# The fourth row tile's split before the norms, and the first two row tiles turned together and multiplied by halves of W

### What does this kernel compute?

```python
Wh = jnp.matmul(h, W)
Wh = Wh.reshape(B, N, H, F).transpose(0, 2, 1, 3)
Wh1 = jnp.matmul(Wh, a[:, :, :F, :])
Wh2 = jnp.matmul(Wh, a[:, :, F:, :])
e = jax.nn.leaky_relu(Wh1 + Wh2, negative_slope=ALPHA)
mask = (adj == 0)[:, None, :, :]
att = jax.nn.softmax(jnp.where(mask, NEG_INF, e), axis=-1) * adj_weight[:, None, :, :]
h_prime = jnp.matmul(att, Wh).transpose(0, 2, 1, 3).reshape(B, N, H * F)
out = jax.nn.elu(h_prime)
# x = layernorm(x + out)      (adj_weight is adj)
```

### What was edited?

On TensorE, the transposes of tiles 0 and 1 both come first, and in batch 0 the two tiles take turns: half 0 of W for tile 0 and tile 1, then half 1 for both. SyncE issues the load of tile 1 before W. On ScalarE and VectorE, `split_x` of tile 3 moves in front of the norms (and on ScalarE the planes of the next batch), and ahead of the split of product tile 1; the planes of tile 3 go behind the two adjacency reads, the planes of the next batch's tile 0 go behind the exponentials; the next batch's tile 0 is split ahead of product tile 2. On VectorE, `coefs` comes before the join of tile 2, and the join of tile 3 after two `scale`s and an `elu`. SyncE's turn of the next batch's tile 2 comes before two stores and two loads.

```diff
--- before.py
+++ after.py
@@ -274,24 +274,24 @@
                     store_y(b - 1, 1)
                 if after > 0:
                     turn_x(b + 1, 1)
+                load_next_x(b, 0, before)
+                load_next_x(b, 1, before)
+                if after > 1:
+                    load_next_stage(b + 2, 0, 4 * b + 5)
+                if after > 0:
+                    turn_x(b + 1, 2)
                 if before > 0:
                     store_y(b - 1, 2)
                     store_y(b - 1, 3)
-                load_next_x(b, 0, before)
-                load_next_x(b, 1, before)
                 load_next_x(b, 2, before)
                 load_next_x(b, 3, before)
-                if after > 1:
-                    load_next_stage(b + 2, 0, 4 * b + 5)
-                if after > 0:
-                    turn_x(b + 1, 2)
 
             load_stage(0, 0)
+            load_stage(0, 1)
             for c in range(C):
                 for k in range(K):
                     sp.dma_start(w_stage(k, c), w_rows[k][:, cols(c)]).then_inc(w_in[c][k], 16)
                 if c == 0:
-                    load_stage(0, 1)
                     load_adj(0, 0)
                     load_adj(0, 1)
             sp.dma_start(p_sb[:, :, :].rearrange("p s d -> p (s d)"),
@@ -409,6 +409,25 @@
                                       x_stage[:, t, k * P:(k + 1) * P], ident[:, :])
                 mm.then_inc(xT_turned, 1)
 
+            def wh_half(t, c, w_arrives):
+                for k in range(K):
+                    if w_arrives:
+                        pe.wait_ge(w_lo_done, K * c + k + 1)
+                    for i, (xs, ws) in enumerate(((xT_hi, w_hi), (xT_hi, w_lo), (xT_lo, w_hi))):
+                        mm = pe.matmul(pairs[:, WH_PAIR[t], cols(c)], xs[:, t % 2, k, :], ws[:, k, cols(c)],
+                                       start=(k == 0 and i == 0), stop=(k == K - 1 and i == 2))
+                return mm
+
+            def first_wh_tiles():
+
+                for c in range(C):
+                    for t in range(2):
+                        if c == 0:
+                            pe.wait_ge(xT_lo_done, t + 1)
+                        mm = wh_half(t, c, t == 0)
+                        if c == C - 1:
+                            mm.then_inc(wh_summed, 1)
+
             def wh_tile(b, t, before):
                 n = 4 * b + t
 
@@ -419,15 +438,7 @@
                     else:
                         pe.wait_ge(v_done, n - T + 1)
                 for c in range(C):
-                    bank = pairs[:, WH_PAIR[t], cols(c)]
-                    for k in range(K):
-                        if before == 0 and t == 0:
-                            pe.wait_ge(w_lo_done, K * c + k + 1)
-                        for i, (xs, ws) in enumerate(((xT_hi, w_hi), (xT_hi, w_lo), (xT_lo, w_hi))):
-                            mm = pe.matmul(bank, xs[:, t % 2, k, :], ws[:, k, cols(c)],
-                                           start=(k == 0 and i == 0), stop=(k == K - 1 and i == 2))
-                    if before == 0 and t == 0 and c == 0:
-                        turn_x(1)
+                    mm = wh_half(t, c, False)
                 mm.then_inc(wh_summed, 1)
 
             def agg_tile(b, t):
@@ -449,15 +460,19 @@
                 mm.then_inc(agg_summed, 1)
 
             def batch(b, s, before, after):
-                wh_tile(b, 0, before)
-                if before > 0:
+                if before > 0:
+                    wh_tile(b, 0, before)
                     for t in range(T):
                         agg_tile(b - 1, t)
-                for t in range(1, T):
-                    wh_tile(b, t, before)
+                    wh_tile(b, 1, before)
+                else:
+                    first_wh_tiles()
+                wh_tile(b, 2, before)
+                wh_tile(b, 3, before)
 
             pe.wait_ge(consts, 6)
             turn_x(0)
+            turn_x(1)
             whole_loop(pe, batch)
             for t in range(T):
                 agg_tile(B - 1, t)
@@ -577,14 +592,12 @@
                 if before > 0:
                     split_wh(p, 3, before - 1, WH_PAIR[3])
                     split_x(b, 1, False)
-                part_planes(b, 3, before)
                 read_adj(b, s, 0, before)
                 read_adj(b, s, 1, before)
                 if before > 0:
                     raise_powers(p)
+                part_planes(b, 3, before)
                 split_x(b, 2, False)
-                if after > 0:
-                    part_planes(b + 1, 0, 1)
                 if before > 0:
                     exp_v(p, 0, before - 1)
                     exp_v(p, 1, before - 1)
@@ -592,26 +605,29 @@
                 split_wh(b, 0, before, WH_PAIR[0])
                 if before > 0:
                     exp_v(p, 3, before - 1)
+                if after > 0:
+                    part_planes(b + 1, 0, 1)
                 keep_adj(b, s, 0, before)
                 read_adj(b, s, 2, before)
                 keep_adj(b, s, 1, before)
                 read_adj(b, s, 3, before)
-                if after > 0:
-                    part_planes(b + 1, 1, 1)
+                split_x(b, 3, False)
+                split_wh(b, 1, before, WH_PAIR[1])
                 if before > 0:
                     norm(p, 0)
                     norm(p, 1)
-                split_wh(b, 1, before, WH_PAIR[1])
-                split_x(b, 3, False)
+                if after > 0:
+                    part_planes(b + 1, 1, 1)
                 keep_adj(b, s, 2, before)
+                if after > 0:
+                    split_x(b + 1, 0, False)
+                split_wh(b, 2, before, WH_PAIR[2])
+                if after > 0:
+                    part_planes(b + 1, 2, 1)
                 if before > 0:
                     norm(p, 2)
                     norm(p, 3)
                 keep_adj(b, s, 3, before)
-                split_wh(b, 2, before, WH_PAIR[2])
-                if after > 0:
-                    split_x(b + 1, 0, False)
-                    part_planes(b + 1, 2, 1)
 
             split_x(0, 0, True)
             for c in range(C):
@@ -770,15 +786,15 @@
                     weigh(p, 3, before - 1, WH_PAIR[3])
                     split_x(b, 1, False)
                     score(p, 3)
+                    coefs(p, 1 - s, before - 1)
                 join(b, 2)
-                if before > 0:
-                    coefs(p, 1 - s, before - 1)
                 split_x(b, 2, False)
-                join(b, 3)
                 if before > 0:
                     scale(p, 0, before - 1, AGG_PAIR[0])
                     scale(p, 1, before - 1, AGG_PAIR[1])
                     elu(p, 0)
+                join(b, 3)
+                if before > 0:
                     scale(p, 2, before - 1, AGG_PAIR[2])
                     elu(p, 1)
                     scale(p, 3, before - 1, AGG_PAIR[3])
@@ -792,25 +808,28 @@
                     row_stats(p, 0, before - 1)
                     row_stats(p, 1, before - 1)
                     wait_for_stats(p, 1, before - 1)
-                    row_stats(p, 2, before - 1)
+                split_x(b, 3, False)
+                if before > 0:
                     row_mean(0)
                     row_mean(1)
+                split_wh(b, 1, WH_PAIR[1])
+                if before > 0:
+                    row_stats(p, 2, before - 1)
                     row_stats(p, 3, before - 1)
                     wait_for_stats(p, 3, before - 1)
-                split_wh(b, 1, WH_PAIR[1])
-                split_x(b, 3, False)
+                weigh(b, 1, before, WH_PAIR[1])
                 if before > 0:
                     row_mean(2)
                     row_mean(3)
                 if after > 0:
                     join(b + 1, 0)
-                weigh(b, 1, before, WH_PAIR[1])
                 score(b, 1)
+                if after > 0:
+                    split_x(b + 1, 0, False)
                 split_wh(b, 2, WH_PAIR[2])
-                if after > 0:
-                    split_x(b + 1, 0, False)
+                weigh(b, 2, before, WH_PAIR[2])
+                if after > 0:
                     join(b + 1, 1)
-                weigh(b, 2, before, WH_PAIR[2])
                 score(b, 2)
 
             split_x(0, 0, True)
```

More of the change, by code:

```diff
@@ L276, in batch @@
                     turn_x(b + 1, 1)
-                if before > 0:
-                    store_y(b - 1, 2)
-                    store_y(b - 1, 3)
                 load_next_x(b, 0, before)
                 load_next_x(b, 1, before)
-                load_next_x(b, 2, before)
-                load_next_x(b, 3, before)
                 if after > 1:
@@ L287, in batch @@
                     turn_x(b + 1, 2)
+                if before > 0:
+                    store_y(b - 1, 2)
+                    store_y(b - 1, 3)
+                load_next_x(b, 2, before)
+                load_next_x(b, 3, before)
             load_stage(0, 0)
+            load_stage(0, 1)
             for c in range(C):
```

(6 more changed lines are left out.)

### What does the profiler show before the change?

The page is one execution under the profiler, slowest core; times in us unless marked ns, Lnnn a source line. Parts: engine busy times, 40 slices in busy tenths (PEclk is TensorE's granted clock), DMA queues, the critical chain, the costliest instruction groups (busy, mean ns, idle before and its releaser), DMA issues.

```text
span 1932.6 us, 25176 instructions
## 1 busy us (share of the span) xinstructions
PE 1876.6 (97%) x8210; PEld 1542.6 (80%) x8210; DVE 1402.7 (73%) x1745; ACT 1081.9 (56%) x1327; POOL 496.2 (26%) x715
## 2 busy tenths in 40 slices
PE   7899999999999999999999999999999999999994
PEld 6788888888888888888888888888888888888883
DVE  4667777677776787776777777777767767768775
ACT  4556655556555566555565555655555665556653
POOL 0123322133322233221233212332212332213323
PEclk9999999999999999999999999999999999999997
DMA  7666556755566655557555666655676655665532
GB/s 242 167 185 169 153 160 160 202 172 168 133 171 185 185 168 153 162 160 203 172 172 132 170 179 185 171 159 152 166 198 180 173 135 160 178 193 174 170 78 98
DMA packets 407913, 323.34 MB, mean 167 GB/s; under 512 B 340176, under 2 KB 340176, under 8 KB 407760
## 3 DMA queue, kind: packets, MB, share of 16 engines
q1 hardware_dynamic: 407888, 323.03, 60.2%
HBM read 173.02 MB, written 67.11 MB: 124 GB/s over the span
## 4 chain that ended last, share of the span: by engine, by line
DVE 24%; DMA 18%; issue 15%; ACT 13%; POOL 12%; PE 11%; SPq 5%; DVEq 1%; ACTq 0%; POOLq 0%
DMA turning<-turning 18%; PE pairs L427 8%; DVE p_sb L745 6%; DVE stats L754 5%; POOL x_sb L347 4%; DVE xT_lo L661 4%; POOL rstd L354 3%; SPq L252 3%; ACT p_sb L566 3%; ACT p_sb L568 3%; PE pairs L447 3%; ACT wh_hi L555 3%; POOL var_eps L352 3%; DVE wh_lo L676 2%; DVE x_joined L670 2%
## 5 line engine op out<-in xcount | busy, mean ns | idle before, releaser
L427 PE MATMUL pairs<-w_hi,xT_hi 128*128 128x512 f32 x2048 | 802.9, 392 | 26.7 <-DVE xT_lo L661 20.6
L427 PE MATMUL pairs<-w_lo,xT_hi 128*128 128x512 f32 x2048 | 798.9, 390 | 0.0
L427 PE MATMUL pairs<-w_hi,xT_lo 128*128 128x512 f32 x2048 | 798.6, 390 | 0.0
L347 POOL TENSOR_TENSOR x_sb<-p_sb,x_sb 128x1024 f32<-128x1024 f32 x128 | 308.0, 2406 | 1048.8 <-DVE p_sb L745 1048.8
L427 PEld LDWEIGHTS pairs<-w_hi,xT_hi 128*128 128x128 f32 x2048 | 385.7, 188 | 118.9 <-DVE xT_lo L661 36.4
L427 PEld LDWEIGHTS pairs<-w_hi,xT_lo 128*128 128x128 f32 x2048 | 385.7, 188 | 80.7
L427 PEld LDWEIGHTS pairs<-w_lo,xT_hi 128*128 128x128 f32 x2048 | 385.9, 188 | 79.4
L527 ACT ACTIVATE turning<-x_stage 128x2048 uint16<-128x2048 uint16 x126 | 240.2, 1906 | 363.2 <-DMA turning<-turning 363.2
L447 PE MATMUL pairs<-wh_hi,adjT 128*128 128x512 f32 x1024 | 399.6, 390 | 3.7 <-DVE prod L683 3.5
L447 PE MATMUL pairs<-wh_lo,adjT 128*128 128x512 f32 x1024 | 399.1, 390 | 0.0
L676 DVE TENSOR_TENSOR wh_lo<-pairs,wh_hi 128x1024 fp32r<-128x1024 f32 x128 | 156.1, 1219 | 227.3 <-ACT wh_hi L555 227.3
(11 more groups left out here) (54 smaller groups left out, 983.8 us busy)
## 6 DMA issues: line engine op xcount, KB each, us to landing
x_stage<-in_x SPq DMA_DIRECT2D x128, 512.0 KB, 3.7
x_sb<-in_x SPq DMA_DIRECT2D x128, 512.0 KB, 6.0
out<-x_sb SPq DMA_DIRECT2D x128, 512.0 KB, 2.7
adj_int<-in_adj SPq DMA_DIRECT2D x128, 256.0 KB, 3.3
v_sb<-in_W SPq DMA_DIRECT2D x8, 256.0 KB, 6.7
x_sb<-in_W SPq DMA_DIRECT2D x8, 256.0 KB, 7.3
adjT_b<-adj_b SPq DMA_TRANSPOSE x128, 3.6
turning<-turning SPq DMA_TRANSPOSE x126, 5.0
```

The lines of the kernel that those rows point to most:

```text
L347: pool.tensor_tensor(x_sb[:, t, :], p_sb[:, t % 2, :], x_sb[:, t, :], ALU.add).then_inc(res_done, 1)
L427: mm = pe.matmul(bank, xs[:, t % 2, k, :], ws[:, k, cols(c)], start=(k == 0 and i == 0), stop=(k == K - 1 and i == 2))
```

### How long did it take before?

| | before |
|---|---|
| median of 3 runs | 1933.51 us |
| profiled execution's own time | 1934.65 us |
| its span in the profile | 1932.6 us |
| TensorE busy (8210 matmuls) | 1876.6 us, 97% |
| VectorE busy | 1402.7 us, 73% |
| ScalarE busy | 1081.9 us, 56% |
| GpSimd busy | 496.2 us, 26% |
| mean busy share of the DMA queue | 60.2% |
| granted TensorE clock, mean | 0.993 |

### What happened to the run time?

Run time went down by 1.7%.

The changed kernel takes 1902.13 us (median of 4 runs, 1901.85 to 1902.71) where the kernel before takes 1934.39 us (1930.76 to 1938.58): a ratio of 0.9833, 95% interval 0.9812 to 0.9853, or 32 us less.

What follows compares the result with a forecast made beforehand. The prediction took TensorE, busy 97% of the span, to bound the kernel. It summed 15.7 + 4 + 7.5 = 27 us, less 1 us, so 1933.5 - 26 = 1907.5 us, range 1902 to 1920.

Steps and rivals of the forecast that it cites:

- Nearly all of the 15.7 us of waits goes: TensorE, 120 to 1850 us: nearly all of its 26 waits for x tiles' low parts, 15.7 us, would go.
- About 4 us from the new start: Start of batch 0: 2.97 us wait for W's second half plus 2.6 us slow matmuls, minus 1.6 us, saved.
- the 1.6 us taken off for it: Start of the kernel: loading tile 1 ahead of W would delay the first matmul by an estimated 1.6 us.
- 4.9 + 2.6 us from tile 3 of batch 0: Batch 0, tile 3: the 4.90 us wait and 2.6 us of slow matmuls after it would go, 7.5 us.
- the 13 forecast: After each of two batch 0 waits, some 13 matmuls start 0.43 us apart, not 0.229: about 2.6 us each time.
- The way to the other side: Next batch's tile 0 planes parted later: TensorE waits 1.1 us more in 31 batches, 34 us, about 1941; slower 0.04.
- the 1 us taken off for what stays: Whole sum: 1 us deducted from the 27 us gain for what stays of the waits.

### Why was the prediction right in its direction and cause, and where its terms were off?

**The main cause.** In the batches behind the first, ScalarE did the two norms of the batch before ahead of the high part of x tile 3 and of product tile 1, and the norms waited for GpSimd's factors. Tile 3's low part (VectorE's, which needs the high part) was ready only as or after TensorE wanted it: 15.7 us of waits between 120 and 1850 us. With these two splits alone moved in front of the norms on ScalarE, the kernel took 1912.9 us where the kernel before took 1937.2, and all waits between 120 and 1850 us were gone. With them moved in front of the parting of the next batch's tile 1 into planes as well, it took 1906.7 against 1937.7, which is 28 to 31 of the change's 32 us (31 by these times; 28 by the spans, 1904.2 us against 1900.3 for the whole change). The other moves give the rest: the whole change without its new start took 1903.3 us, and with it 1902.1.

**"Nearly all of the 15.7 us of waits goes": right in mechanism, the term was mis-sized.** All of it went, but it was worth 24.9 us (110 more matmuls in 1730 us at 0.2266 us each), not 15.7. A wait as the profile lists it starts at the end of the last matmul and ends with the start of the next, while matmuls in flow overlap: each lasts 0.39 us and the next starts after 0.227. One interruption of the kernel before shows what is lost (start, duration, wait in brackets):

```profile
644.85 0.39 PE L427 MATMUL pairs<-w_hi,xT_lo 128*128 128x512 f32 x1
645.62 0.50 PE L427 MATMUL pairs<-w_hi,xT_hi 128*128 128x512 f32 x1 [0.39 <-DVE xT_lo L661]
645.96 0.39 PE L427 MATMUL pairs<-w_lo,xT_hi 128*128 128x512 f32 x1
...
647.80 0.39 PE L427 MATMUL pairs<-w_hi,xT_hi 128*128 128x512 f32 x1
```

The first and last row are ten starts apart: 2.95 us, where ten in flow take 2.27. The wait listed as 0.39 us cost 0.68. The 0.29 us on top, for each of the 26 waits listed or of the 29 batches in that stretch (1730 / 58.9), make 7.5 to 8.4 of the 9.2 us by which the term was short. Counted over all matmuls of the stretch before, the time by which each starts later than 0.227 us after the last adds up to 24.9 us, so nothing is left over. (Beside the 26 there was one more wait, of 0.2 us, not for an x tile but for VectorE's scaling of an aggregate; the prediction left it out.)

**"About 4 us from the new start": wrong in its size, and the step that failed is that it took this gain as one that stays.** The start itself did more than forecast. The wait of 2.97 us for W went, and the load of tile 1 ahead of W delayed the first matmul by W by 0.3 us (9.66 against 9.36 us), not by the 1.6 us taken off for it. TensorE was through with tiles 0 and 1 at 33.5 us (35.45 - 1.91), where the kernel before starts tile 2 at 38.98. But with the new start alone the kernel took 1936.8 us against 1937.2: tile 2 then cost a wait of 3.52 us, and tile 3 still one of 6.43, as both are set by the transposes and by ScalarE's list. With the splits reordered, undoing the start cost about 1 us (1903.3 against 1902.1), which the intervals of the ratios do not separate from nothing. I had said that a wait lengthens the run unless something later absorbs it, and did not look at what came later in batch 0.

**"4.9 + 2.6 us from tile 3 of batch 0": right that this wait pays, too large by about a tenth, and its cause was not named.** Batch 0 has no norms. There ScalarE stood at the planes of the next batch's tile 1 until a transpose had landed, with the split of tile 3 behind. With the splits in front of the norms only, the wait stayed (5.97 us); in front of the planes it was 1.70 us and the kernel 6.3 us faster. The slow matmuls after a wait were also fewer than the 13 forecast: in the kernel before 8 started from 54.92 to 58.42 us, in 3.50 us where the flow takes 1.81, so 1.7 us and not 2.6, and the term is 6.6 us and not 7.5. (In three of the other runs 12 or 13 followed the wait for tile 3, which was longer there, 5.83 to 6.43 us.) In the whole change a wait of 2.09 us for tile 3 and one of 1.91 for tile 2 remain. Start and tile 3 together gave 7.7 us (34 matmuls), not 11.5.

**The way to the other side did not come.** The prediction feared that the planes of the next batch's tile 0, parted some 14 us later, would make TensorE wait for that tile in every batch, 34 us in all. They were parted later, by about 12 us counted from the product of tile 3 (612.06 us for a product at 629.3; before, 616.44 for one at 645.6). Yet the low part of that tile is done at 631.7 us (630.47 + 1.23), and TensorE, which multiplies tiles 1, 2 and 3 from 607.52 us on, 10.88 us each, takes it up at about 640.2: 8.5 us of slack, as estimated.

**The sum.** 15.7 + 4 + 7.5 - 1 = 26 us was forecast and 32 measured. One term was 9 us too small, the two of batch 0 together about 4 too large, and the 1 us taken off for what stays was not needed. The errors partly cancelled, and the measured 1902.13 us lies at the very low end of the range, 1902 to 1920. That it lies inside, by 0.13 us, is luck as much as anything; the direction and the cause were foreseen.

### What carries over to other kernels?

Where one engine is nearly always busy, look for its small repeated waits and follow the item it waits for back through every in-order list it crosses; here it stood behind unrelated work on ScalarE directly, and again through VectorE's order, and moving the x tile's split alone gave nothing. Price such a wait by the starts of the instructions around it, or by counting instructions in equal stretches, not by the idle time listed, which here was 15.7 of 24.9 us. And a gain at the start of a pipeline counts only if the next item's supply is early too: work out when the supplier can deliver before adding it to the sum.

### What did the runs show of the hardware?

In flow, these float32r matmuls with 512 columns start 0.2266 us apart, and at the lower clock 0.43 (22.09 to 22.52 us before). The Trainium skill, page "TensorE: Matmul & The Clock Gate", section "Wait — 56ns, not 53.3ns?", gives 426.7 ns for 512 columns cold, that is at the lower clock, with which this trace agrees, and 215.7 ns warm, where this trace has 226.6; the measurement decides here.

The same wait of 3.50 us before the last products was followed by the clock in two ways. Before, the matmuls are slow at once (granted clock 0.50 from 1895.2 to 1898 us); the changed kernel starts six at full pace (0.97 from 1862.2 to 1863.7 us) and is slow only after them (0.50 from 1863.8 to 1866 us). First the kernel before, then the changed one:

```profile
1895.14 0.80 PE L447 MATMUL pairs<-wh_hi,adjT 128*128 128x512 f32 x1 [3.50 <-DVE prod L683]
1895.73 0.63 PE L447 MATMUL pairs<-wh_lo,adjT 128*128 128x512 f32 x1
```

```profile
1862.22 0.50 PE L458 MATMUL pairs<-wh_hi,adjT 128*128 128x512 f32 x1 [3.50 <-DVE prod L699]
1862.56 0.39 PE L458 MATMUL pairs<-wh_lo,adjT 128*128 128x512 f32 x1
...
1863.79 0.63 PE L458 MATMUL pairs<-wh_hi,adjT 128*128 128x512 f32 x1
```

A matmul of 0.63 us stands for the lower of the two levels, 1.2 GHz, and one of 0.39 for 2.4 GHz. So the matmuls at the lower clock need not follow the wait directly. Nor is their number fixed by its length: after the same wait of 2.97 us for W 6 started 0.43 us apart in the kernel before, and 8 in the run with the two splits in front of the norms. The waits of 1.91 and 2.09 us in the changed kernel's batch 0 were followed by matmuls at full pace, those of 2.97 and 4.90 us in the kernel before by matmuls of 0.63 us.

That moving tile 3's split alone gave nothing (1938.1 against 1937.2 us) shows VectorE holding to the order of its list: tile 3's high part was written at 637.07 us, and its low part began only at 646.48, behind that of product tile 1, which waited 3.85 us for ScalarE. The Trainium skill, page "TensorE: Matmul & The Clock Gate", section "Architectural detail: the array is 16× 32×32, not 1× 128×128", says "ACT/DVE are strict FIFO", that is, ScalarE and VectorE take their instructions in order, and this run agrees.
